# The last graph's softmax by groups of 16 columns during its gather, with all four experts beside it

## The diff under test

The full-width scans go. VectorE computes scores, running maxima, exponents and running sums for each group of 16 columns as it arrives, carrying maxima and sums from group to group, and each group's rows are stored at once. ScalarE takes each group's exponentials between the chunks of the experts. All four experts run in this block. Afterwards one small pass corrects, for each partition, the row of the one node that began on an earlier partition: it fetches 128 rows, scales them, adds what came from earlier partitions, writes them back, and then the node rows are gathered as before. Indices are taken straight from the loaded edges, with no copy. Loads of weights wait until the set-up on VectorE is done, since the bias and the hidden tile share memory.

```diff
-                    def fetch(t0, i, many):
-                        pool.wait_ge(free, t0 // RG + i + 1)
-                        pool.tensor_copy(ring_i[:, i, 0:many], edges[:, bass.ds(t0 + i * RG, many), 0]).then_inc(staged, 1)
-                        pool.wait_ge(staged, t0 // RG + i + 1)
-                        pool.sem_inc(asked, 1)
-                        for j in range(many):
-                            pool.indirect_dma_start(
-                                out=ring[:, i, j, :], out_offset=None, in_=io["gat"],
-                                in_offset=bass.IndirectOffsetOnAxis(ap=ring_i[:, i, j:j + 1], axis=0),
-                            ).then_inc(got[i], 16)
...
-                    def take(link, t0, i, many):
-                        v.wait_ge(got[i], (t0 // (2 * RG)) * (16 * RG) + 16 * many)
-                        link(v.tensor_copy(vals[:, :, bass.ds(t0 + i * RG, many)].rearrange("p c t -> p t c"),
-                                           ring[:, i, 0:many, :]))
-                        v.sem_inc(free, 1)
...
-            segment_scan(nc, "sa", S, work[:, :, :], vals[:, CH + NH:C24, :], keep[:, :], joins, GC, ALU.add)
...
-            segment_scan(nc, "sb", S, best[:, :, :], work[:, :, :], keep[:, :], joins, GC, ALU.max)
-            segment_scan(nc, "sc", S, logits, best[:, :, :], keep[:, :], joins, GC, ALU.max, reverse=True)
...
-        segment_scan(nc, "sd", S, total, pay[:, :, :], keep[:, :], joins, GC, ALU.add)
...
-            experts = Experts1(c2, io, S, EARLY, NX1)
...
-                    sp.dma_start(io["gsum"].rearrange("(p t) c -> p t c", p=P), flat).then_inc(sent, 16)
-                    sp.wait_ge(sent, 16)
...
+RG = 16
+GROUPS = [(lo, min(RG, GC - lo)) for lo in range(0, GC, RG)]
+NGG = len(GROUPS)
...
+        walk_last(nc, io, S, joins, goes_on, once, last, end_row, end_top, first_top, outs)
+        settle_last(nc, io, S, goes_on, once, last, end_row, end_top, first_top, gates)
+
+
+def walk_last(nc, io, S, joins, goes_on, once, last, end_row, end_top, first_top, outs):
+
+
+    RAISE_AT = {n: min(NX1 * NCH1 * (NT // U) - 1, (457 * n) // 100 + 3) for n in range(NGG)}
...
+        ring = c.sb("ring", [P, 2, RG, GCOLS])
...
+                sp.wait_ge(set_up, 1)
+                experts.load(sp)
+                view = io["gsum"].rearrange("(p t) c -> p t c", p=P)
+                for n, (lo, many) in enumerate(GROUPS):
+                    sp.wait_ge(packed, n + 1)
+                    sp.dma_start(view[:, lo:lo + many, :], row[:, 0:many, :]).then_inc(sent, 16)
+                    sp.wait_ge(sent, 16 * (n + 1))
...
+                pool.wait_ge(loaded, 4 * 16)
+                pool.indirect_dma_start(
+                    out=first_row[:, :], out_offset=None, in_=io["gat"],
+                    in_offset=bass.IndirectOffsetOnAxis(ap=edges[:, 0, 1:2], axis=0)).then_inc(first_in, 16)
+                for n, (lo, many) in enumerate(GROUPS):
+                    if n >= 2:
+                        pool.wait_ge(freed, n - 1)
+                    for j in range(many):
                         pool.indirect_dma_start(
+                            out=ring[:, n % 2, j, :], out_offset=None, in_=io["gat"],
+                            in_offset=bass.IndirectOffsetOnAxis(ap=edges[:, lo + j, 0:1], axis=0)).then_inc(got[n % 2], 16)
...
+                def raise_scores(n):
+                    a.wait_ge(scored, n + 1)
+                    part = cut(arg, n, NH)[1]
+                    a.activation(part, part, ACT.Exp).then_inc(raised, 1)
+
+                def beside(k):
+                    for n in range(NGG):
+                        if RAISE_AT[n] == k:
+                            raise_scores(n)
+
+                experts.begin(a)
+                experts.activate(a, outs, beside)
...
+                once.find(v, link, S, keep, joins, edges[:, 0, 1:2], GP)
+                v.sem_inc(set_up, 1)
+                experts.split_bias(v)
+                link = linker(v, step)
+                v.wait_ge(first_in, 16)
...
+                def score_group(n):
...
+                    v.wait_ge(got[n % 2], 16 * sum(GROUPS[i][1] for i in range(n % 2, n + 1, 2)))
+                    vals = by_edge(ring, n)
+                    starts = s[:, :, 1:many + 1]
+                    link(v.tensor_scalar(starts, mine.unsqueeze(1).to_broadcast([P, NH, many]), -1.0, 1.0, ALU.mult, ALU.add))
+                    link(v.tensor_tensor(ds[:, :, 1:many + 1], vals[:, CHG + NH:GCOLS, :], starts, ALU.mult))
+                    link(v.tensor_tensor_scan(flat_u, flat_ks[:, 0:ALL], flat_ds, 0.0, ALU.mult, ALU.add))
+                    link(v.tensor_tensor(ds[:, :, 1:many + 1], vals[:, CHG:CHG + NH, :], u[:, :, 1:many + 1], ALU.add))
+                    link(v.scalar_tensor_tensor(starts, ds[:, :, 1:many + 1], 0.2, ds[:, :, 1:many + 1], ALU.mult, ALU.max))
+                    link(v.tensor_tensor_scan(flat_ds, gate[:, 0:ALL], flat_s, -BIG, ALU.add, ALU.max))
+                    if many < RG:
+                        link(v.memset(gate[:, ALL:ALL + 1], -BIG))
+                    link(v.tensor_tensor_scan(flat_t[:, ::-1], gate[:, 1:ALL + 1][:, ::-1], flat_ds[:, ::-1], -BIG,
+                                              ALU.add, ALU.max))
+                    if n + 1 < NGG:
+                        v.tensor_copy(cut(score, n + 1, NH)[0][:, :, 0], t[:, :, many])
+                    else:
+                        v.tensor_copy(end_top[:, :], t[:, :, many])
+                    link(v.tensor_tensor(flat_a, flat_s, flat_t, ALU.subtract))
+                    v.sem_inc(scored, 1)
+                    link(v.tensor_tensor(s[:, :, 1:many + 1], t[:, :, 1:many + 1],
+                                         once.first_gate[:, lo:lo + many].unsqueeze(1).to_broadcast([P, NH, many]), ALU.add))
+                    link(v.tensor_reduce(seen[:, :], s[:, :, 1:many + 1], AX.X, ALU.max))
+                    link(v.tensor_tensor(first_top[:, :], first_top[:, :], seen[:, :], ALU.max))
+
+                def add_group(n):
+
+                    lo, many = GROUPS[n]
+                    _, flat_ks = cut(keeps, n, GROW)
+                    made, flat_made = cut(sums, n, GROW, 1)
+                    ex = cut(arg, n, NH)[0]
+                    vals = by_edge(ring, n)
+
+                    def heads(x):
+                        return x.rearrange("p (h e) t -> p h e t", h=NH)
+
+                    v.wait_ge(raised, n + 1)
+                    if n >= 1:
+                        v.tensor_tensor(made[:, 0:CHG, 0].rearrange("p (h e) -> p h e", h=NH),
+                                        carry[:, 0:CHG].rearrange("p (h e) -> p h e", h=NH),
+                                        ex[:, :, 0].unsqueeze(2).to_broadcast([P, NH, NX1]), ALU.mult)
+                        v.tensor_tensor(made[:, CHG:GROW, 0], carry[:, CHG:GROW], ex[:, :, 0], ALU.mult)
+                    for h in range(NH):
+                        v.tensor_tensor(made[:, h * NX1:(h + 1) * NX1, 1:many + 1], vals[:, h * NX1:(h + 1) * NX1, :],
+                                        ex[:, h:h + 1, 1:many + 1].to_broadcast([P, NX1, many]), ALU.mult)
+                    link(v.tensor_copy(made[:, CHG:GROW, 1:many + 1], ex[:, :, 1:many + 1]))
+                    v.sem_inc(freed, 1)
+                    link(v.tensor_tensor_scan(flat_made, flat_ks, flat_made, 0.0, ALU.mult, ALU.add))
+                    v.tensor_copy(carry[:, :], made[:, :, many])
+                    if n >= 1:
+                        v.wait_ge(sent, 16 * n)
+                    link(v.tensor_copy(row[:, 0:many, :].rearrange("p t c -> p c t"), made[:, :, 1:many + 1]))
+                    v.sem_inc(packed, 1)
+
+                score_group(0)
+                for n in range(NGG):
+                    if n + 1 < NGG:
+                        score_group(n + 1)
+                    add_group(n)
+                v.tensor_copy(end_row[:, :], carry[:, :])
...
+def settle_last(nc, io, S, goes_on, once, last, end_row, end_top, first_top, gates):
...
+                pool.wait_ge(sided, 1)
+                pool.indirect_dma_start(
+                    out=row[:, :], out_offset=None, in_=io["gsum"],
+                    in_offset=bass.IndirectOffsetOnAxis(ap=once.first_end[:, 0:1], axis=0),
+                    bounds_check=GP - 1, oob_is_err=False).then_inc(row_in, 16)
+                pool.wait_ge(corrected, 1)
+                pool.indirect_dma_start(
+                    out=io["gsum"], out_offset=bass.IndirectOffsetOnAxis(ap=once.first_end[:, 0:1], axis=0),
+                    in_=row[:, :], in_offset=None, bounds_check=GP - 1, oob_is_err=False).then_inc(row_out, 16)
+                pool.wait_ge(row_out, 16)
+                for t in range(NT):
+                    pool.indirect_dma_start(
+                        out=node[:, t, :], out_offset=None, in_=io["gsum"],
+                        in_offset=bass.IndirectOffsetOnAxis(ap=last[:, t:t + 1], axis=0)).then_inc(fetched, 16)
...
```

(228 more changed lines are left out.)

293 lines of the change are left out of this document (124 added, 169 removed).

## The program it belongs to

```python
h = (x_flat @ W_gat).reshape(M, HEADS, NUM_EXPERTS)
src = jnp.concatenate([edge_index[0], loops])
dst = jnp.concatenate([edge_index[1], loops])
a_src = (h * att_src).sum(-1)
a_dst = (h * att_dst).sum(-1)
e = jax.nn.leaky_relu(a_src[src] + a_dst[dst], negative_slope=0.2)
e_max = jax.ops.segment_max(e, dst, num_segments=M)
ee = jnp.exp(e - e_max[dst])
denom = jax.ops.segment_sum(ee, dst, num_segments=M)
alpha = ee / (denom[dst] + 1e-16)
msg = h[src] * alpha[:, :, None]
agg = jax.ops.segment_sum(msg, dst, num_segments=M).reshape(M, HEADS * NUM_EXPERTS) + b_gat
scores = _layernorm(agg, ln_gamma, ln_beta).reshape(M, HEADS, NUM_EXPERTS).mean(1)
topk_s, topk_i = jax.lax.top_k(scores, TOP_K)
w = jax.nn.softmax(topk_s, axis=-1)
for ei in range(NUM_EXPERTS):
    g = jnp.where(topk_i == ei, w, 0.0).sum(-1)
    hh = jax.nn.gelu(x @ W1[ei] + b1[ei], approximate=False)
    out = out + g[..., None] * (hh @ W2[ei] + b2[ei])
```

## The kernel as it stood

| | us |
|---|---|
| time, median of 3 runs (2918.35 to 2928.01) | 2918.88 |
| the profiled execution: own time | 2935.89 |
| its span | 2934.2 |
| POOL busy in the span | 1804.3 |
| DVE busy | 1752.0 |
| PE busy | 1464.5 |
| ACT busy | 1044.3 |
| gather of edge rows, 281 DMAs (line 2399): busy, idle before them | 269.0, 98.2 |
| gather of node rows, 25 DMAs (line 2511): busy, idle before them | 23.7, 21.7 |

### One profiled run, no edit

The page is one execution under the profiler, slowest core; times in us unless marked ns, Lnnn a source line. Parts: engine busy times, 40 slices in busy tenths (PEclk is TensorE's granted clock), DMA queues, the critical chain, the costliest instruction groups (busy, mean ns, idle before and its releaser), DMA issues. The chain is left out here.

```text
span 2934.2 us, 25753 instructions
## 1 busy us (share of the span) xinstructions
PE 1464.5 (50%) x6497; PEld 1023.9 (35%) x6497; DVE 1752.0 (60%) x4075; ACT 1044.3 (36%) x3114; POOL 1804.3 (61%) x1824
## 2 busy tenths in 40 slices
PE   5774347612659278473332333323317499950092
PEld 3332235411635123352222222222205377740071
DVE  6666668657565242577999999999957300002815
ACT  3443224320113011102667666677634123310030
POOL 2777647775376446275777777777737577775030
PEclk8776557655579579685555555555556699985596
DMA  7765436651367214126888888888851210000101
GB/s 233 268 201 193 148 123 213 200 170 54 123 199 209 72 56 144 47 65 183 278 279 274 273 276 280 279 275 277 272 169 29 55 10 9 10 9 7 54 4 44
DMA packets 188198, 444.89 MB, mean 152 GB/s; under 512 B 46795, under 2 KB 104441, under 8 KB 181095
## 3 DMA queue, kind: packets, MB, share of 16 engines
q0 software_dynamic: 96096, 241.88, 28.2%
q1 hardware_dynamic: 82389, 192.69, 18.2%
q10 hardware_dynamic: 9586, 8.93, 0.9%
HBM read 289.33 MB, written 164.17 MB: 155 GB/s over the span
## 5 line engine op out<-in xcount | busy, mean ns | idle before, releaser
L359 POOL DMA_INDIRECT graph_agg<-s_table,graph_src x416 | 427.1, 1027 | 214.5 <-issue 105.5
L1862 POOL DMA_INDIRECT ae_kv<-s_keys_values,graph_src x416 | 400.7, 963 | 146.1 <-issue 111.6
L1919 ACT ACTIVATE ae_kv<-ae_kv,ae_arg 128x64 f32<-128x64 f32 x1664 | 402.7, 333 | 1.7
L2399 POOL DMA_INDIRECT a_ring<-s_gat,a_ring_i x281 | 269.0, 957 | 98.2 <-issue 83.8
L700 DVE SCALAR_TENSOR_TENSOR f_sums<-f_sums,graph_keep,graph_agg 128x256 f32<-128x256 f32 x416 | 202.0, 486 | 168.9 <-ACT graph_agg L548 157.8
L1877 PE MATMUL ae_p_t<-ae_types_bf,ae_pick 52*64 52x512 bf16 x104 | 65.6, 630 | 465.9 <-ACT ae_hotT L1904 454.9
L1381 POOL DMA_INDIRECT s_sorted<-sort_z_record,sort_z_place_i x195 | 206.4, 1058 | 117.0 <-issue 57.6
L1867 POOL DMA_INDIRECT all_xnT<-s_queries,graph_pair_row x208 | 202.5, 974 | 63.4 <-issue 63.4
L1891 PE MATMUL ae_p_r<-ae_rel,ae_hotT 64*128 64x64 f32 x832 | 190.7, 421 | 76.4 <-ACT ae_hotT L1906 76.4
L548 ACT ACTIVATE graph_agg<-graph_agg,edge_w 128x256 f32<-128x256 f32 x416 | 175.1, 497 | 132.1 <-DMA graph_agg<-s_table,graph_src 132.1
L2430 DVE COPY f_values<-a_ring 128x384 f32 (+2 forms) x18 | 11.4, 632 | 347.4 <-DMA a_ring<-s_gat,a_ring_i 347.4
(11 more groups left out here) (614 smaller groups left out, 3363.1 us busy)
## 6 DMA issues: line engine op xcount, KB each, us to landing
s_sums<-ae_sums SPq DMA_DIRECT2D x52, 1040.0 KB, 5.5
s_sums<-f_sums SPq DMA_DIRECT2D x104, 512.0 KB, 3.0
sort_z_row<-in_edge_row SPq DMA_DIRECT2D x20, 832.0 KB, 4.9
s_queries<-in_x SPq DMA_DIRECT2D x3, 3200.0 KB, 13.4
s_slots<-e_rows SPq DMA_DIRECT2D x14, 512.0 KB
e_rows<-s_slots SPq DMA_DIRECT2D x14, 512.0 KB
s_outs<-e_made_y ACTq DMA_DIRECT2D x14, 512.0 KB, 3.6
graph_agg<-s_table,graph_src POOLq DMA_INDIRECT x416, 3.1
```

Of the source, the lines that this page charges most:

```text
L359: pool.indirect_dma_start(out=rows[:, n % WR, j, :], out_offset=None, in_=io["table"], in_offset=bass.IndirectOffsetOnAxis(ap=S.src[:, t:t ...
L1862: pool.indirect_dma_start(out=kv[:, n % AR, j, :], out_offset=None, in_=io["keys_values"], in_offset=bass.IndirectOffsetOnAxis(ap=S.src[:, ...
L1919: ins = a.activation(part, part, ACT.Copy, scale=arg[:, n % 2, h, j + 1:j + 2])
L2399: pool.indirect_dma_start(out=ring[:, i, j, :], out_offset=None, in_=io["gat"], in_offset=bass.IndirectOffsetOnAxis(ap=ring_i[:, i, j:j + ...
```

## On the chip

New time over old: 0.9916, so faster.

| | before | after |
|---|---|---|
| time, us, median of 4 runs each | 2923.45 (2918.35 to 2928.67) | 2900.6 (2897.45 to 2908.63) |
| ratio of the times, 95% interval | | 0.9916 [0.9889, 0.9944] |
| the profiled execution: own time, span | 2935.89, 2934.2 | 2908.63, 2906.9 |
| stage begins (first DMA of the edges) | 2317.21 | 2319.79 |
| last gathered group reaches VectorE | 2694.56 | 2786.11 |

The kernel is faster by 0.8%, 23 us by the medians. From the begin of the stage its gather now takes 466.3 us to the last group where it took 377.4, 89 us more; from the last group to the combine it takes 68.2 us where it took 187.0, 119 us less. The stage is 29.9 us shorter; the spans of the profiled pair differ by 27.3, since the stage begins 2.6 us later in the changed kernel.

A forecast was written before the change was run, and what follows sets the result against it. GpSimd's gathers were taken to set the last stage's pace, then VectorE alone; 115 us saved behind the gather less 90 lost inside it gave 25 us faster, 2894 us, range 2868 to 2918.

The forecast's parts named there:

- The saving behind the gather: Last graph's stage, from last gathered group reaching VectorE to the combine: 187 us falls to about 72, saving 115 us.
- 11, 11, 34 and 16 us: After the gather: finishing last two groups and storing rows; mending split nodes; 25 node gathers with landing; norm and gating.
- The stops of the gather: GpSimd, two-slot ring: group n+2 cannot be requested while n+1 arrives; 16 stops of 6.8 us, 108 in all.
- 1.6, 3.4, 1.4, 0.4: Us within each GpSimd stop: landing, chain of twelve small operations, six more up to the release, wake-up.
- The requests: GpSimd's gather: 281 requests at 1.25 us, 351 us against 371 from first request to last arrival before.
- The experts: Last graph's gather block: the fourth expert fits; ScalarE's exponentials wait for the groups, so experts end with them.
- The sum: Whole kernel, combine unchanged: 115 us saved less 90 lost, 25 us faster, 2894 us.
- The way to a slower kernel: Gather stops cost 9.5 us each through slower links or wake-ups: 43 us more lost, 2937 us; slower overall 0.10.

## Afterwards

### Why the prediction was right, and where its terms were off

The change makes the kernel 0.8% faster (ratio 0.9916, interval 0.9889 to 0.9944; 2923.45 to 2900.6 us), because it saves 119 us behind the last graph's gather and loses 89 us inside it. The loss comes from where VectorE frees a slot of the gather's ring: behind the scores of the next group, which need all of that group's rows. With the sums, and in them the release, put ahead of the next scores and nothing else changed, the kernel took 0.9605 of the time before. The forecast was 25 us faster, to 2894 us, out of 115 saved and 90 lost, counted from a median of 2918.88 us, which a fourth run moved to 2923.45.

- **The saving behind the gather** was put at 187 us falling to 72; it fell to 68.2. The parts were 11, 11, 34 and 16 us and measured 10.3, 10.2, 32.3 and 15.3. The forecast did not say which part of the old 187 us goes with what. The kernel before, run without its late fourth expert, was 46 us faster, and its two waits for ScalarE in the last block fell from 17.2 and 29.8 us to 0.36 each: so that expert's exposed time is 46 us. The other 73 are the scans over 281 columns with the store of all sums: 93.1 us from the last group to the first node request, where the last two groups and the mending now take 20.5. The gather of the node rows is as long as it was.
- **The stops of the gather** take most of that saving back. With two slots of 16 columns in the ring, and the release placed in the sums of group n behind the scores of group n+1, GpSimd was forecast to stand 16 times for 6.8 us. It stood 16 times, 101.4 us in all, 6.3 us each with the 0.30 us that any request waits. The parts held: 1.33 us landing, 3.32 us scores, 1.21 us sums, 0.33 us wake-up in the stop that was taken apart (forecast 1.6, 3.4, 1.4, 0.4). The sums up to the release are seven operations and not the six of the forecast, and its wake-up had no row to stand on.
- **That this order is the cause** is shown on the chip from two sides. With a third slot and the same order of work every stop went, the stretch from the first request to the combine became 84 us shorter than with the change as it is, and the kernel took 0.9591 of the time before (0.9568 to 0.9614). With two slots and each group's sums computed ahead of the next group's scores, waits for the release fell to 2.3 us, and the time was 0.9605 (0.9556 to 0.9654). Neither run changes what is computed or which work stands beside the gather, only when a slot is free again. In both the experts, and no longer the gather, end last: that is why 101 us of stops gave back 84.
- **The requests** were put at 351 us in all and took 358 (275.4 busy and 82.5 of gaps): this term missed by 7 us. The first request behind a stop took 1.44 us rather than 0.95 in nearly every case, which makes some 8 us over 16 stops, and a few beside the loading of the weights took up to 1.7 us. The forecast also counted the 0.30 us ahead of a group's first request twice, in the requests and in the stop, 5 us in all. That the longer requests and stops 0.5 us shorter than forecast cancel is luck; so the last group landed 89 us later where 90 had been said.
- **The experts** were said to fit, since ScalarE's exponentials wait for the groups. ScalarE stood ready 14 times, 94.8 us in all, until the scores were there (the row below: count, busy time and mean, idle time before and what ended it), and none of VectorE's sums waited for an exponential. So the exponentials never held a slot, and the last activation of the experts ended at 2789.8, 3.7 us after the last group had arrived:

```profile
L2355 ACT ACTIVATE a_arg<-a_arg 128x68 f32<-128x68 f32 (+1 forms) x18 | 4.6, 258 | 94.9 <-DVEq L2432 94.8
```

- **The sum** came out at 29.9 us within the profiled pair's stage (564.4 to 534.5 us) and 22.9 us by the medians; the forecast of 25 lies between, and its 2894 us are 6.6 us under the measured median. The combine is unchanged, 52.6 us to the end of the span in both.

The way to a slower kernel that the forecast named needed stops of 9.5 us, and they stayed at 6.3.

### What to carry to other kernels

A ring of two slots is a double buffer only if a slot is released before the next group is waited for: look in the consumer's program for the wait that stands ahead of the release, and price landing, that work and the wake-up once for each group. When a pipelined order "score the next, then sum this" is brought in, either add a slot or put the sum first; here each was worth another 3% on top of the change. Small stops between many groups can take back most of what a serial tail gave: here 101 us in 16 stops against 119 us. Add both on one time line before counting the gain.

### What the runs showed of the hardware

In the block of the gather and the experts ScalarE loaded a function table 36 times, 18 times for the experts' Gelu and 18 times for the exponentials between their chunks. The timeline of ScalarE in the changed kernel:

```profile
2362.58 0.95 ACT L2748 ACTIVATE a_hid<-a_p_hidden,a_b 128x384 f32<-128x384 f32 x2 [3.37 <-PE a_p_hidden L2704]
2363.55 1.28 ACT L2355 ACT_TABLE_LOAD   x1
2364.84 0.26 ACT L2355 ACTIVATE a_arg<-a_arg 128x68 f32<-128x68 f32 x1
2365.12 1.28 ACT L2748 ACT_TABLE_LOAD   x1
2366.89 0.95 ACT L2748 ACTIVATE a_hid<-a_p_hidden,a_b 128x384 f32<-128x384 f32 x2 [0.49 <-PE a_p_hidden L2704]
```

A load takes 1.28 us, starts 0.02 us after the activation ahead of it and is followed by the exponential within 0.01 us. The Trainium skill, page "ScalarE: Activation LUTs", section "What ACT_TABLE_LOAD costs", counts some 1380 ns of drain besides the 1283 ns; no such gap appears beside these loads, and the measurement decides. The loads fitted into the time that ScalarE waits for the next chunk, 3.4 us in most cases: with the third slot, where no group holds it up, TensorE stayed busy for the whole of each 50 us stretch from 2350 to 2700, at a granted clock of 1.00 (2.4 GHz):

```profile
2400.00:2450.00 50.00, 50.00 (x215) 38.55 (x214) 16.69 (x70) 22.60 (x34) 38.04 (x40) 1.00 0.13 17
...
2600.00:2650.00 50.00, 50.00 (x214) 38.53 (x213) 12.35 (x50) 22.26 (x34) 36.55 (x39) 1.00 0.12 16
```

The columns are the stretch, its length, busy us and instructions of TensorE, of its weight loads, VectorE, ScalarE and GpSimd, the granted clock, the DMA share and GB/s. TensorE began 213 to 215 products in each such stretch, and 213 to 216 in the kernel before between 2350 and 2600, where no exponential stands between the chunks. In the changed kernel, where TensorE waited 9 times for ScalarE's activations, 40.7 us in all, it was busy 39.7 us of the stretch from 2600 to 2650, and the mean granted clock was 0.90, between the levels of 2.4 and 1.2 GHz:

```profile
2600.00:2650.00 50.00, 39.69 (x155) 29.81 (x154) 12.20 (x50) 14.78 (x24) 28.81 (x31) 0.90 0.09 14
```

It cost no time there, since the groups set the pace.
